# Rotation of W_down in a vision-tower kernel: second pass split in two halves, first W_in loads issued after its fourth store

**Profile.** How to read it: one execution, slowest core, us unless ns; L and a number is a source line. 1 busy time by engine, 2 the same in 40 slices (tenths; PEclk the granted TensorE clock), 3 DMA queues, 4 the chain that set the end, 5 groups by cost and what they waited for, 6 DMA issues and landing times.

```text
span 498.3 us, 11455 instructions; the slowest of 8 cores (487.4 to 498.3 us)
## 1 busy us (share of the span) xinstructions
PE 398.1 (80%) x4082; PEld 314.2 (63%) x4082; DVE 335.4 (67%) x728; ACT 248.9 (50%) x404; POOL 175.1 (35%) x171
## 2 busy tenths in 40 slices
PE   0944926336867889789879888979989999999997
PEld 0311325314745677667767776868868888888886
DVE  3899943666777979898898988444557566653010
ACT  1431660155845567888888777331156565552000
POOL 0799770004262345568487466250000000000000
PEclk9985975555978899999999999999999999999999
DMA  6989980062041263556653681570001344210000
GB/s 153 326 254 242 293 317 5 5 177 94 1 159 69 75 237 107 170 129 188 157 195 86 206 212 24 84 219 4 1 0 44 110 150 166 86 44 12 22 22 33
DMA packets 20920, 60.78 MB, mean 122 GB/s; under 512 B 3744, under 2 KB 9728, under 8 KB 18176
## 3 DMA queue, kind: packets, MB, share of 16 engines
q1 hardware_dynamic: 20864, 60.04, 40.2%
HBM read 50.48 MB, written 9.56 MB: 120 GB/s over the span
## 4 chain that ended last, share of the span: by engine, by line
PE 42%; DVE 18%; issue 8%; DMA 7%; ACT 3%; POOL 2%; DVEq 0%; SPq 0%; ACTq 0%; POOLq 0%
PE m_pi L735 11%; PE m_nb L735 10%; PE m_pg L735 10%; DMA m_rs<-scratch_rs 3%; DVE m_dec L1239 3%; DVE m_dec L1245 3%; PE m_py L735 3%; PE m_pt L735 2%; DMA m_dec<-scratch_decay 2%; DVE m_dec L1248 2%; PE m_py L819 2%; DVE m_xt L1231 2%; DMA scratch_rs<-m_sd 1%; POOL m_yg L1571 1%; DVE m_sd L1262 1%
## 5 line engine op out<-in xcount | busy, mean ns | idle before, releaser
L735 PE MATMUL m_pi<-m_xsp,w_hi 128*128 128x257 f16 x576 | 102.9, 283 | 3.5 <-ACT m_zs L1024 2.1
L735 PE MATMUL m_pi<-m_xsp,w_lo 128*128 128x257 f16 x288 | 81.5, 283 | 0.0
L735 PEld LDWEIGHTS m_pi<-m_xsp,w_hi 128*128 128x128 f16 x576 | 55.0, 101 | 17.9 <-issue 7.9
L235 PE MATMUL s_rot<-s_wd_in,s_had 128*128 128x512 f32 x64 | 34.2, 671 | 27.5 <-DMA s_wd_in<-scratch_turned 13.8
L448 POOL TENSOR_TENSOR w_lo<-w_st,w_hi 128x1024 f16<-128x1024 f32 x18 | 39.1, 2178 | 40.3 <-ACT w_st L443 40.3
L735 PE MATMUL m_nb<-m_xsp,w_hi 128*128 128x257 f16 x256 | 44.1, 273 | 1.2 <-ACT m_xs L1191 1.1
L735 PE MATMUL m_pg<-m_xsp,w_hi 128*128 128x257 f16 x256 | 44.1, 273 | 0.0
L235 PEld LDWEIGHTS s_rot<-s_wd_in,s_had 128*128 128x128 f32 x64 | 11.1, 208 | 49.8 <-issue 49.8
L819 PE MATMUL m_py<-m_dec,m_xt 128*64 128x257 f32 x128 | 22.0, 407 | 23.3 <-DVE m_dec L1248 23.3
L1239 DVE TENSOR_TENSOR_SCAN m_dec<-m_dec,m_nb 128x257 f32<-128x257 f32 x64 | 38.6, 666 | 0.0
L1518 DVE SCALAR_TENSOR_TENSOR m_xs<-m_pg,m_acc,m_xs 128x257 f32<-128x257 f32 x32 | 15.5, 485 | 32.9 <-PE m_pg L735 29.8
(11 more groups left out here) (327 smaller groups left out, 1064.7 us busy)
## 6 DMA issues: line engine op xcount, KB each, us to landing
m_dec<-scratch_decay SPq DMA_DIRECT2D x16, 772.0 KB, 5.9
w_st<-in_W_in SPq DMA_DIRECT2D x9, 1024.0 KB, 8.4
w_st<-in_W_ug SPq DMA_DIRECT2D x16, 512.0 KB, 5.6
s_wd_in<-in_W_down SPq DMA_DIRECT2D x4, 1024.0 KB, 12.8
scratch_turned<-s_wd_out SPq DMA_DIRECT2D x16, 256.0 KB, 6.1
s_wd_in<-scratch_turned SPq DMA_DIRECT2D x4, 1024.0 KB, 12.3
scratch_w_down<-s_wd_out SPq DMA_DIRECT2D x4, 1024.0 KB, 13.0
m_o_st<-in_W_out SPq DMA_DIRECT2D x8, 512.0 KB, 7.2
```

Of the source, the lines that this page charges most:

```text
L235: nc.tensor.matmul(rot[n % 2][:, :], matrix[:, :], wd_in[:, n, :], start=True, stop=True).then_inc(rotated, 1)
L735: ins = nc.tensor.matmul(dst, lhs, rhs, start=start and k == first and m == 0, stop=end and k == stop - 1 and m == 2)
```

**Old kernel.**

| what | value |
|---|---|
| time, median of 3 runs | 502.59 us (498.96 to 502.64) |
| profiled execution, own time | 499.8 us |
| span of its slowest core (core 2) | 498.3 us |
| spans of the eight cores | 487.4 to 498.3 us |
| busy share of the span: TensorE, VectorE, ScalarE, GpSimd | 80%, 67%, 50%, 35% |
| second-pass copy by ScalarE (L271, 128x512) | 597 ns each, 32 in all |
| 1024 KB load of W_in, issue to landing, stretch 30 to 110 us | 11.4 us median |
| finish of the W_in split by GpSimd (L448), four operations | 65.27 to 73.68 us |
| first instructions of the layer block | 97.8 us |

**Reference program.**

```python
K = 2.0 * jnp.einsum('chn,hnl->chl', Ct, V).real        # V = exp(dA_log * l), l = 0..511: the state block
h = concatenate([cls_tok, K], axis=1)                   # 257 tokens of 512
h = h + attn(layernorm(h))                              # W_in, convolution, scan, gate, W_out
h = h + ffn(layernorm(h))                               # W_up, W_gate, then:
    x = fwht(x * SU_dp) / SCALE                         # Walsh-Hadamard transform over 2048
    x = x @ W_down.T * (Wscale_dp * SCALE)
```

**Change tried.** The second pass of the rotation is split: no product ahead of chunk 0 of the sums, eight ahead of chunk 1, eight ahead of chunk 2. The loads of W_in are issued behind the fourth store of the second pass instead of the first. ScalarE copies out all 32 products in a single loop, as it did before.

```diff
-TURNED = (16, 16, 16, 16)
+TURNED = (0, 8, 16, 16)
...
                 sp.wait_ge(rot_out, PHI + 4 * i + 4)
                 sp.dma_start(scratch["w_down"][:, 4 * i:4 * i + 4, :], wd_out[:, (4 + i) % RING_WD, :, :]).then_inc(wd_stored[4 + i], 16)
-                if i == 0:
+                if i == 3:
                     keep["prefetch"](sp)
...
-            for n in range(PHI + TURNED[0]):
+            for n in range(PHI + PHI):
                 turned(n)
```

**Outcome.** New time over old: 1.0101, so slower.

The kernel became slower by 1.0%: 504.9 us median of 10 runs (503.37 to 506.24), against 499.74 us for 10 runs of the kernel before. The ratio is 1.0101, with a 95% interval of 1.007 to 1.0132. The profiled execution took 503.37 us; its slowest core is now core 0, with a span of 501.8 us. In a few executions one die runs at a lower clock and the time is some per cent longer: the medians count these, the ratios leave them out, so a ratio is not the quotient of the medians beside it.

A forecast was written before the change was run, and what follows sets the result against it. TensorE's sums were to reach the last copy at 92.7 us, 2.2 sooner, but the W_in split to end at about 97.8, nearly using up that gain. The block end moves about -1 us: 501.5 us, range 497 to 506.5.

The forecast's parts named there:

- The sums start 0.9 us after the rotation did, at 45.5: Start of the sums on TensorE: GpSimd hands over chunk 0's last table at 45.51, 0.9 us later than the rotation started.
- Eight us for chunk 0 and 8.6 for the first half, then 6.5 for chunk 1: TensorE from 45.5: chunk 0 takes 8 us under the W_down reload, eight products 8.6 at 1.07 each, chunk 1 6.5.
- The second half at 8.6, chunk 2 at 8: TensorE after chunk 1: eight more products take 8.6 us, ending the rotation at about 77.2; chunk 2 then takes 8.
- The gain forecast: Gaps in TensorE's sums: instructions can arrive while it rotates, so the last copy starts at 92.7 against 94.93, 2.2 us sooner.
- Chunk 3 at 7.5: Last chunk of sums on TensorE: it takes 7.5 us, bringing the sums to 92.7.
- the path of the sums: TensorE's chunks 0 to 3 with the rotation's halves between, from 45.5 to 92.7, against 94.93 before.
- The loads issued at 78, landed from 87, the path of the split done at 97.8: End of the state block: W_in loads land from 87, ScalarE's split takes 8.5 us and last copies 2.3, ending about 97.8.
- The strongest way to the other side: End of the state block: loads land 4 us later, slow chunks 2 and 3, split ends at 102; kernel 506.5 us.

**Why the prediction was wrong.**

Forecast was 501.5 us as the likeliest case, about 1 us less than the 502.59 us that three runs of the kernel before had given; measured was 504.9 us, 5 us more than that kernel (499.74 us in ten runs), though inside the range of 497 to 506.5. That it lies inside is in part luck: the range hung on the high 502.59, and 1 us less than 499.74 would have been 498.7.

The main cause, shown by runs, is where the first loads of W_in, 2 MB, stand once the rotation is in halves. Behind the fourth store, which now has to wait until 81.4 us, they do two things. They come so late that the split of W_in into f16 parts, by ScalarE and GpSimd, is the last work of the state block: it ended at 103.12 us on core 0, and the layer block began 0.31 us behind it. And they fall on the last of the four chunks of sums, where they hold back TensorE, which stands idle waiting to issue: it took 12.6 us, against 7.6 before. In the mean of the cores VectorE's last copy of the sums starts 2.4 us later than before (96.1 against 93.7) and the block ends 4.4 us later (101.0 against 96.6). The other 2.0 us are the split, and since it comes last, a shorter last chunk alone would not have moved the end.

With the same halves and the loads moved to where the first half of the rotation runs, the kernel took 498.28 us against 499.85 for the kernel before (ratio 0.9978, 0.9954 to 1.0003), and the loss was gone. With the halves and the loads behind the first store, as before the change, it took 504.48 against 500.65: the split was no longer last, but the second chunk of sums, which the loads now met, took 10.3 us instead of 4.9 (mean of the cores). With the loads late and the rotation in one piece it took 500.39 against 500.65. So the new place of the loads costs nothing measurable by itself, and the halves cost only with loads that meet a chunk of the sums, or come too late for the split.

The forecast followed two paths to the end of the block: the sums, chunks 0 to 3, with the rotation's two halves of eight products ahead of chunks 1 and 2; and the split of W_in behind its loads. Point by point, on core 0 after the change:

- **The sums start 0.9 us after the rotation did, at 45.5.** They started at 47.45 there, 2.0 us later than forecast: a chunk multiplies parts of two tables, u and v, and needs table u from VectorE too, whose last part ended at 47.3. The prediction had read only GpSimd's table.
- **Eight us for chunk 0 and 8.6 for the first half, then 6.5 for chunk 1.** Chunk 0 and the half took 17.3 us against 16.6, and chunk 1, from 64.75 to 71.18, took 6.4. Right to 0.7 us.
- **The second half at 8.6, chunk 2 at 8.** The half took 9.5 us, from 71.18 to 80.64, and chunk 2 5.1. The gain forecast, that code comes in while TensorE rotates, is there and was larger than priced: 4.6 us for chunk 2 behind the rotation's last copy, in the mean of the cores, against 7.2 for it behind a chunk.
- **Chunk 3 at 7.5.** This is the step that failed on the path of the sums, and it turned their sign: it took 12.6 us. The prediction had itself put the long chunks of the kernel before down to heavy transfers, but counted the late loads against the split alone and priced chunk 3 as if none ran. When idle loads that nobody reads were put there, in a kernel with early loads, chunk 3 went from 7.8 to 12.2 us (mean of the cores) and the ratio to the kernel before from 1.0075 to 1.0152. The terms add up: 2.0 + 0.7 - 0.1 + 0.9 - 2.9 + 5.1 is 5.7 us over the 92.7 forecast for the start of the last copy, which is 98.4, where it began; before it was 94.93.
- **The loads issued at 78, landed from 87, the path of the split done at 97.8.** This is the step that failed on the path that ended the block. The path was the right one, but its first term, the issue at 78, was 6 us too early. TensorE ended the rotation at 80.7 instead of 77.2, ScalarE's last copy of it ended at 81.4, and SyncE came to the loads at 83.99, behind the store and the load of W_dt, whose issue alone took 2.10 us. From there the forecast held: the data was there at 92.36, 8.4 us later (8 to 11 were forecast), and GpSimd ended the split 10.8 us behind that (8.5 + 2.3 were forecast), at 103.12, 2.2 us behind VectorE's last copies (98.38 + 2.55 = 100.93). With two of the sixteen products put ahead of chunk 0 and the loads still late, the sums were done as early as in the kernel before (last copy at 93.8 against 93.7, mean of the cores); the block still ended 2.2 us later than there, and the kernel took 503.55 us against 499.85.
- **The strongest way to the other side: loads that share the transfers with the last stores and land 4 us later, chunks 2 and 3 slowed, the split ends the block at 102, 506.5 us.** The outcome is close to this, but not by its reason: the loads were late because they were issued late, and landed within the 8 to 11 us forecast. Chunk 3 was slowed, chunk 2 was not. It had been given as the exception and was nearest to the case.

What stays open: no run changed the code's own size or path, so that the gaps are TensorE waiting for its code is read from the traces alone. They show it closely. In the seven kernels profiled here, on all their cores, TensorE went on with the sums 312 times after more than 1 us of idle time with the releaser "issue"; each time a single packet of 16 KB in the queue named "instruction" (q8) had landed 1.0 to 1.6 us before, however long the gap, from 1.1 to 8.25 us. And the bursts break at the same matmul on all cores, wherever the loads run: 175, 81, 153, 103, 130, 127, 128 and 127 matmuls in each of the four kernels with no product ahead of chunk 0. What the loads change is when the packet starts: on core 0 after the change it started 4.49 us after the burst ahead of it had begun where the loads ran (94.03 and 89.54), and 1.11 us where the DMA engines were idle (97.39 and 96.28). The Trainium skill, "Runtime: NRT & Kernel Launch", section "Instruction fetch mechanics", has the engines fetch code in such blocks through a DMA queue, which agrees with the bursts.

**What to carry to other kernels.**

Where an engine runs many tiny instructions (here 256 matmuls and 256 weight loads in 7 us), large transfers can cost it time even when it needs none of their data, so a change that moves a load must be priced against what runs under the load's new place, not only against who waits for it. Long work of few instructions was the better place for them here: under eight large products of the rotation the loads cost nothing that shows in the time. When such work is split or moved, the loads that lay under it have to move with it, and still come early enough for the work that waits for them. A gap with the releaser "issue" under busy DMA engines, ended about 1.4 us after a packet of the instruction queue has landed, is the sign to look for, and loads that nobody reads are a cheap test of it.

**What the runs showed of the hardware that was not expected.**

The wait to issue is not gone when the transfers are: in the last chunk of the sums of the changed kernel the second gap lasted until 96.28 us, though the DMA engines were 0.11 busy from 94 to 96. The packet of the instruction queue started only at 94.03, landed at 94.96, and the sums went on 1.3 us later. With almost no data moving, the gaps of that chunk were still 1.7 to 3 us in the kernels with the halves and earlier loads, so the sums are held by issue more than by TensorE's clock: a burst of about 128 matmuls took 1.98 us at a granted clock of 0.50, the level of 1.2 GHz (from 96.28 us), and 1.46 us at 1.00, that of 2.4 GHz (from 80.64 us).

Loads without a reader were as harmful as any: 2 MB of them made one chunk 4.4 us longer (12.2 against 7.8, mean of the cores) and the kernel nearly 4 us slower.
